# Level weights of levels 0 to 5 formed in 32-column tiles, in four banks in turn

## The chip, the cores and the metric

The kernel runs on the 8 cores of one Trainium2 chip, two cores for each of the 4 batch rows. All eight run the same program without talking to each other, and each stores one half (128 tokens) of its row. Time is device time in microseconds (us) of the slowest core. Three runs of the kernel before gave 323.06, 323.03 and 338.92 us: a median of 323.06 us.

## The reference

A decoder layer on `x` of 4 x 256 x 256: a gated slot attention, a mixture over four context experts chosen by token id, and a top-2 mixture of experts, each followed by a layer norm. The change is in the attention, which for 16 heads is a recurrence over the 256 tokens:

```python
gt = jnp.exp(g_t)
bw = b_t[:, :, None] * w_t
Sk = Sk * gt[:, :, None, :] + k_t[..., :, None] * bw[:, :, None, :]
Sv = Sv * gt[..., None] + bw[..., None] * v_t[:, :, None, :]
s = jnp.einsum('bhd,bhdm->bhm', q_t, Sk) * SCALE
a = jax.nn.softmax(s, axis=-1)
o_t = jnp.einsum('bhm,bhmd->bhd', a, Sv)
```

## The kernel before, in words

The recurrence is done in parallel form. Four groups of four heads go one after another (`body(h, ...)` on every engine, h = 0 to 3). Tokens lie in blocks of 128; a group has 4 heads x 2 blocks = 8 blocks, so a full tile is 128 x 1024. A pair of tokens (later t, earlier j) belongs to the level l at which the two fall into the right and the left half of the same aligned piece of 2^l tokens; level 0 is t = j, level 8 joins the two blocks of a head. Decay products up to the borders of the pieces are kept per level (`p_of`, `q_of`), so each level is a matmul of two scaled operands whose result is valid only where the pair belongs to the level.

A group has two halves. First come the logits, level by level, then softmax (`a_n`, transposed to `a_t`). Then comes the part that the change is about, the **level weights**: out[j, t] = sum over slots m of q_l[m, j] times a[m, t] p_l[m, t]. They fill `wd_t` (128 x 1024, earlier token on the partitions, later token along the columns), and level 8 fills `wx_t`. The output is then `wd_t` and `wx_t` times the values `vc_t` (L777, L780).

How level weights are made before, in each group:

- GpSimd (POOL) multiplies the right-half columns of `a_t` with the decays into `ap_t`, 128 x 512 for a level, in the order `W_ORDER` = 2, 3, 4, 5, 1, 6, 7, 8, with three buffers (L1549). The place in that order is called k, 1 to 8, below.
- TensorE (PE): level 0 is 8 matmuls of 128 x 128 into `SP_` (L722). Levels 2 to 5 are 8 matmuls each of a 128-column stationary tile and 64 moving columns (L753) into `TP[k % 2]`. Level 1 is a sum over partitions of ready products, split into an upper and a lower part, against a matrix of ones (L556, L557). Level 6 is 16 matmuls of 32 x 32 and level 7 is 8 of 64 x 64 (L748); level 8 is 4 of 128 x 128 (L757).
- VectorE (DVE) picks from each bank the entries that belong to the level with `copy_predicated` under a byte mask into `wd_t` (L1305 for level 0, L1317 for the others), and makes the two parts for level 1 (L1324, L1326). Level k + 1 on TensorE waits for the placing of level k - 1 (`wps`), as there are two banks.
- ScalarE (ACT) copies level 8 to `wx_t` (L1087).

The next group's work is written between these steps by hand. On TensorE `piece(8)` and `piece(9)` (decay projections) stand after level 0 and after k = 1, `piece(10)` and `piece(11)` (gate projections) and `w_norms(h + 1)` after k = 4, `diagonal(h + 1)` after k = 8. A piece waits until its bank `J[i % 2]` was read: `piece(10)` for the first decay sigmoid on ScalarE (L900). On VectorE `qk_product`, `w2_lower`, `qk1_product` and `qk_lower` stand between the placings, then `first_logits(h + 1)`. The last group (h = 3) has none of this. Each queue runs strictly in the order written.

The masks come as 128 x 576 floats and are spread over the blocks by GpSimd (`spread_mask`, L1469).

## Time and profile before

| | |
|---|---|
| median of three runs | 323.06 us |
| the profiled execution: its own time, its span on the slowest core (7) | 320.81 us, 319.0 us |
| spans of cores 0 to 7 | 318.0, 314.8, 317.1, 315.1, 317.9, 316.4, 316.0, 319.0 us |
| mean granted TensorE clock of cores 0 to 7 | 0.984, 0.989, 0.989, 0.989, 0.982, 0.982, 0.989, 0.982 |
| busy: TensorE matmul, weight load | 285.4 us (89%), 253.8 us (80%) |
| busy: VectorE, ScalarE, GpSimd | 239.6 (75%), 206.9 (65%), 164.3 us (51%) |

Busy shares are means over the span. A matmul in float32 stands in the records as two matmuls and two weight loads. Instructions overlap at their ends: the distance from one start to the next is what one costs, and its own duration is longer. The granted clock is 1.00 at 2.4 GHz and 0.50 at 1.2 GHz.

The profiled execution starts the level weights of the four groups at about 75, 136, 198 and 252 us; groups 1 and 2 repeat group 0 with the same distances, and only group 0 is shown below.

### The profile page before, as it was taken

Reading aid. Unit: us, or ns where it says so; the run is one execution under the profiler, and the core shown is the slowest. Engines: PE = TensorE matmul, PEld = TensorE weight load, DVE = VectorE, ACT = ScalarE, POOL = GpSimd, SP = SyncE. Lnnn points to the kernel's source line nnn. Section 1 sums busy time; section 2 is a strip of 40 time slices with the busy share of each in tenths; the row PEclk is TensorE's granted clock in tenths of the full one; section 3 lists DMA queues with packets and bytes.
Section 4 is the critical chain, followed back from the end, with each engine's and each line's share of the span. In section 5 each row is a group of like instructions: output and inputs, shape, how many; then the busy total and the mean of one; then the engine's idle time right before and its main releaser. Section 6 shows DMA issues by size and latency. Waiting matters only on the chain. (4 is left out here: it accounts for less than half of the span.)

```text
span 319.0 us, 5558 instructions; the slowest of 8 cores (314.8 to 319.0 us)
## 1 busy us (share of the span) xinstructions
PE 285.4 (89%) x1984; PEld 253.8 (80%) x1984; DVE 239.6 (75%) x453; ACT 206.9 (65%) x428; POOL 164.3 (51%) x140
## 2 busy tenths in 40 slices
PE   6999888999968999998799999978989788999694
PEld 5786878988947989887699998967978687888592
DVE  1488798989997799899969989998755873446462
ACT  1399989868878995596888846967994402313060
POOL 0214199654667984264788831758899381000000
PEclk9999999999999999999999999999999997999879
DMA  6958840212012121031021000017320000000000
GB/s 173 314 110 248 246 125 20 70 46 67 33 40 64 67 68 66 0 98 35 3 92 42 0 2 0 2 36 273 79 120 2 0 2 2 0 0 0 3 0 16
DMA packets 6251, 20.47 MB, mean 64 GB/s; under 512 B 832, under 2 KB 1232, under 8 KB 5968
## 3 DMA queue, kind: packets, MB, share of 16 engines
q1 hardware_dynamic: 6224, 20.12, 20.9%
q8 instruction: 16, 0.26, 0.3%
q14 instruction: 11, 0.09, 0.1%
HBM read 19.97 MB, written 0.15 MB: 63 GB/s over the span
## 5 line engine op out<-in xcount | busy, mean ns | idle before, releaser
L1147 DVE SCALAR_TENSOR_TENSOR pre<-j,taps_t,pre 128x255 f32<-128x255 f32 (+2 forms) x192 | 77.8, 472 | 14.1 <-ACT pre L886 14.1
L516 PE MATMUL j<-x_t,wts 128*128 128x256 f32 x256 | 63.3, 391 | 5.5 <-DVE pre L1147 3.5
L516 PEld LDWEIGHTS j<-x_t,wts 128*128 128x128 f32 x256 | 47.5, 194 | 14.9 <-issue 9.3
L1549 POOL TENSOR_TENSOR ap_t<-a_t,lev 128x512 f32<-128x512 f32 x28 | 37.0, 1339 | 39.2 <-ACT a_t L1081 24.9
L1529 POOL TENSOR_TENSOR s_t<-s_t,tm_t 128x512 f32<-128x512 f32 x28 | 35.9, 1281 | 19.2 <-DVE tm_t L1250 18.9
L886 ACT ACTIVATE pre<-j,taps_t 128x256 f32<-128x256 f32 x64 | 26.7, 472 | 21.3 <-PE j L516 21.3
L753 PEld LDWEIGHTS t<-ap_t,lev 128*128 128x128 f32 x256 | 29.8, 192 | 2.5 <-issue 1.6
L679 PE MATMUL s<-am_t,rt_t 128*128 128x128 f32 x224 | 30.1, 279 | 1.6 <-issue 0.6
L753 PE MATMUL t<-ap_t,lev 128*128 128x64 f32 x256 | 30.0, 274 | 1.7 <-DVE wd_t L1317 1.2
L679 PEld LDWEIGHTS s<-am_t,rt_t 128*128 128x128 f32 x224 | 27.2, 191 | 3.2 <-issue 1.5
L1250 DVE TENSOR_TENSOR tm_t<-s,lev 128x512 f32<-128x512 f32 x28 | 19.3, 691 | 13.5 <-PE s L679 13.4
L1317 DVE COPY_PREDICATED wd_t<-msk,t 128x512 f32<-128x512 uint8 (+1 forms) x28 | 24.9, 891 | 5.3 <-PE t L557 2.2
L1562 POOL TENSOR_TENSOR sm<-sm 128x2 f32<-128x2 f32 (+1 forms) x3 | 2.0, 655 | 50.0 <-DVE sm L1375 50.0
L642 PE MATMUL m<-pre,ap_t 128*128 128x128 f32 x192 | 25.5, 275 | 0.0
L642 PEld LDWEIGHTS m<-pre,ap_t 128*128 128x128 f32 x192 | 24.6, 191 | 0.9
L1506 POOL TENSOR_TENSOR lev<-lev 128x512 f32<-128x512 f32 x20 | 24.6, 1232 | 0.0
L1498 POOL TENSOR_TENSOR lev<-lev 128x512 f32<-128x512 f32 x20 | 22.7, 1135 | 3.5 <-ACT lev L1014 3.5
L1039 ACT ACTIVATE rt_t<-t 128x512 f32<-128x512 f32 x28 | 16.4, 586 | 9.7 <-PE t L658 9.7
L1047 ACT ACTIVATE a_t<-lev 128x512 f32<-128x512 f32 x24 | 15.4, 641 | 4.3 <-POOL lev L1506 2.5
L1233 DVE TENSOR_TENSOR am_t<-m,cst 128x512 f32<-128x512 f32 x24 | 16.4, 682 | 1.0 <-PE m L642 1.0
L891 ACT ACTIVATE pre<-pre 128x1024 f32<-128x1024 f32 x16 | 16.5, 1048 | 0.1
L964 ACT ACTIVATE ap_t<-pre 128x512 f32<-128x512 f32 x24 | 15.1, 631 | 1.9 <-PE m L642 1.9
(200 smaller groups left out, 600.3 us busy)
## 6 DMA issues: line engine op xcount, KB each, us to landing
wts<-in_w_proj SPq DMA_DIRECT2D x16, 512.0 KB, 4.4
wts<-in_w_mix SPq DMA_DIRECT2D x1, 2259.0 KB, 11.3
wts<-in_w_low SPq DMA_DIRECT2D x8, 256.0 KB, 4.0
beta_b<-beta_scratch SPq DMA_DIRECT2D x4, 512.0 KB, 5.6
wo_t<-in_w_o SPq DMA_DIRECT2D x4, 512.0 KB, 5.6
pre<-in_w_ctx SPq DMA_DIRECT2D x1, 1024.0 KB, 6.7
cst<-in_consts SPq DMA_DIRECT2D x1, 576.0 KB, 10.7
og_t<-in_masks SPq DMA_DIRECT2D x1, 288.0 KB, 10.0
```

The lines of the kernel that those rows point to most:

```text
L516: mm = nc.tensor.matmul(out, wts[:, o:o + P], x_t[:, c * T:(c + 1) * T], start=(c == 0), stop=(c == DC - 1))
L642: mm = nc.tensor.matmul(out[:, b * P:(b + 1) * P], left_stationary(keys, kl_t, b, l), right_of_batch(queries, b, l), start=True, stop=True)
L679: mm = nc.tensor.matmul(out[:, b * P:(b + 1) * P], buf(rt_t, l)[:, b * P:(b + 1) * P], buf(am_t, l)[:, b * P:(b + 1) * P], start=True, sto ...
L753: mm = nc.tensor.matmul(out[:, i * w2:(i + 1) * w2], q_of(par, l)[:, i * P:(i + 1) * P], ap[:, i * w2:(i + 1) * w2], start=True, stop=True)
L886: nc.scalar.activation(pt(par, which)[:, s * T:(s + 1) * T], J[i % 2][:, j * T:(j + 1) * T], ACT.Copy, scale=tap_col(h, s, which, TAPS - 1 ...
L1147: nc.vector.scalar_tensor_tensor(y[:, n:T], J[i % 2][:, j * T:(j + 1) * T - n], tap_col(h, s, which, TAPS - 1 - n), y[:, n:T], ALU.mult, A ...
L1250: nc.vector.tensor_tensor(compact(buf(tm_t, l), l), compact(SP_[l % 2][:, :], l), decay, ALU.mult).then_inc(sms, 1)
L1317: nc.vector.copy_predicated(right(wd_t[rows, :], l), compact(msk[rows, (l - 1) * HALF:l * HALF], l), compact(TP[k % 2][rows, :], l)).then_ ...
L1498: nc.gpsimd.tensor_tensor(halves(p_of(par, l), u)[:, :, 1, :], hp[:, :, 1, :], hp[:, :, 0, u - 1:u].to_broadcast([P, N // (2 * u), u]), AL ...
L1506: nc.gpsimd.tensor_tensor(halves(q_of(par, l), u)[:, :, 0, :], halves(qv, u)[:, :, 0, :], hp[:, :, 1, u - 1:u].to_broadcast([P, N // (2 * ...
L1529: nc.gpsimd.tensor_tensor(dst, dst, src, ALU.add).then_inc(sas, 1)
L1549: nc.gpsimd.tensor_tensor(compact(ap_t[:, k % APS * HALF:(k % APS + 1) * HALF], l), right(a_t[:, :], l), factor, ALU.mult).then_inc(aps, 1)
```

## The change

Levels 0 to 5 join only tokens within an aligned piece of 32, so their weights lie in 32 x 32 squares on the diagonal of each block. The change computes just these squares. For each block and each of its four pieces q, one matmul takes 32 stationary columns and writes partitions 32q to 32q + 31: 32 matmuls a level, with 32 moving columns for level 0 and 16 for levels 1 to 5. The results are compact (128 x 256 and 128 x 128). Level 1 becomes a level like the others. The banks go round four (`WB`).

VectorE selects level 0 by a product with a diagonal mask and levels 1 to 5 by `copy_predicated`, all into a compact tile `ws_t` (128 x 256), and then places it by four copies of 32 partitions into `wd_t`. Level 6 is still 16 matmuls of 32 x 32, now with compact output, and two copies on VectorE place it. Level 7 has its old shapes and is placed by ScalarE. The two-part split for level 1 goes, and so does the spreading of the masks on GpSimd (the masks come as 128 x 640 bytes). The level-0 matmuls now wait for both halves of `a_t` before the first one. The second half of `diagonal(h + 1)` waits for ScalarE's copy of level 8, whose bank it now shares.

TensorE in a group, at the level weights, first before (L722, L753, L556/L557 t, L748, L757 are levels 0; 2 to 5; 1; 6 and 7; 8. L520 are the pieces of the next group):

```order
L722 MATMUL s<-a_t,bw_t 128x128 x8
L520 MATMUL j<-f_t,wts 128x256 x2
L753 MATMUL t<-ap_t,lev 128x64 x8
L520 MATMUL j<-f_t,wts 128x256 x2
L753 MATMUL t<-ap_t,lev 128x64 x24
L520 MATMUL j<-g_t,wts 128x256 x4
```

and now (L729 is the new helper for levels 0 to 5):

```order
L729 MATMUL s<-a_t,bw_t 32x32 x32
L524 MATMUL j<-f_t,wts 128x256 x2
L729 MATMUL s<-ap_t,lev 32x16 x32
L524 MATMUL j<-f_t,wts 128x256 x2
L729 MATMUL t<-ap_t,lev 32x16 x64
L729 MATMUL s<-ap_t,lev 32x16 x32
L524 MATMUL j<-g_t,wts 128x256 x4
```

Nothing changed places; each level has 32 small matmuls for 8 larger ones. After `w_norms` level 1 follows, which was two matmuls:

```order
L729 MATMUL s<-ap_t,bw_t 32x16 x32
L755 MATMUL t<-ap_t,lev 32x32 x16
L760 MATMUL t<-ap_t,lev 64x64 x8
L764 MATMUL s<-ap_t,lev 128x128 x4
```

VectorE in a group from k = 3 on, before:

```order
L1324 CAST hi_t<-ap_t 128x512
L1326 TENSOR_TENSOR lo_t<-ap_t,hi_t 128x512
L1317 COPY_PREDICATED wd_t<-msk,t 128x64x8
L1180 TENSOR_TENSOR lo_t<-rt_t,hi_t 128x1024
L1317 COPY_PREDICATED wd_t<-msk,t 128x32x16
L1174 TENSOR_TENSOR am_t<-pre 128x512
L1317 COPY_PREDICATED wd_t<-msk,t 128x512
L1317 COPY_PREDICATED wd_t<-msk,t 128x16x32
L1184 TENSOR_TENSOR lo_t<-tm_t,hi_t 128x1024
L1317 COPY_PREDICATED wd_t<-msk,t 64x8x64
```

and now:

```order
L1322 COPY_PREDICATED ws_t<-msk,t 128x16x8
L1190 TENSOR_TENSOR lo_t<-rt_t,hi_t 128x1024
L1322 COPY_PREDICATED ws_t<-msk,s 128x8x16
L1184 TENSOR_TENSOR am_t<-pre 128x512
L1322 COPY_PREDICATED ws_t<-msk,s 128x128
L1333 COPY wd_t<-ws_t 32x8x32 x4
L1338 COPY wd_t<-t 32x8x32 x2
L1194 TENSOR_TENSOR lo_t<-tm_t,hi_t 128x1024
```

`qk_lower` (before L1184, now L1194), for which `diagonal(h + 1)` on TensorE waits, still stands behind all placings but the one of level 7.

The diff, cut:

```diff
 W_ORDER = (2, 3, 4, 5, 1, 6, 7, 8)
-W_ONE = W_ORDER.index(1) + 1
+W_SMALL = 5
+TS = 32
...
+    WB = [SP_[0], SP_[1], TP[0], TP[1], SP_[0], SP_[1], TP[0], TP[1], SP_[1]]
...
             for half in range(2):
+                if half and h > 0:
+                    pe.wait_ge(wxs, h)
                 cols = slice(half * HC, (half + 1) * HC)
                 mm = sum_slots(SP_[half][:, :], hi_t[:, cols], lo_t[:, cols])
...
-            for half in range(2):
-                pe.wait_ge(ats[half], h + 1)
-                for i in range(4 * half, 4 * half + 4):
-                    mm = nc.tensor.matmul(SP_[half][:, i % 4 * P:(i % 4 + 1) * P], bw_t[:, i * P:(i + 1) * P],
-                                          a_t[:, i * P:(i + 1) * P], start=True, stop=True)
-            mm.then_inc(w_d, 1)
+            def near_tiles(bank, stationary, moving, width):
+                for i in range(NBLK):
+                    for q in range(P // TS):
+                        n = i * (P // TS) + q
+                        mm = nc.tensor.matmul(bank[q * TS:(q + 1) * TS, i * width:(i + 1) * width],
+                                              stationary[:, n * TS:(n + 1) * TS], moving[:, n * width:(n + 1) * width],
+                                              start=True, stop=True)
+                return mm
+
+            pe.wait_ge(ats[0], h + 1)
+            pe.wait_ge(ats[1], h + 1)
+            near_tiles(WB[0], bw_t, a_t, TS).then_inc(w_d, 1)
             piece(2 * T_G)
...
-                if l == 1:
-                    pe.wait_ge(pz_l, h + 1)
-                else:
-                    pe.wait_ge(aps, 8 * h + k)
-                if k <= 2:
+                pe.wait_ge(aps, 8 * h + k)
+                if k in (2, 3):
                     pe.wait_ge(mxs, 2 * h + 2)
-                else:
-                    pe.wait_ge(wps, 8 * h + k - 1)
-                out = TP[k % 2]
+                elif 4 <= k <= 7:
+                    pe.wait_ge(wsl, 6 * h + k - 3)
+                elif k == 8:
+                    pe.wait_ge(wsl, 6 * h + 6)
+                out = WB[k]
...
+                if l <= W_SMALL:
+                    mm = near_tiles(out, q_of(par, l), ap, TS // 2)
...
-            pe.wait_ge(wps, 8 * h + 8)
+            pe.wait_ge(wps, 4 * (h + 1))
+            pe.wait_ge(w6s, 2 * (h + 1))
+            pe.wait_ge(w7s, h + 1)
             pe.wait_ge(wxs, h + 1)
...
+            act.wait_ge(w_d, 9 * h + 8)
+            nc.scalar.activation(wd_t[0:P // 2, :].rearrange("p (i t) -> p i t", t=P)[:, :, P // 2:P],
+                                 WB[7][0:P // 2, :].rearrange("p (i t) -> p i t", t=P // 2), ACT.Copy).then_inc(w7s, 1)
             act.wait_ge(w_d, 9 * h + 9)
...
-                nc.vector.copy_predicated(right(wd_t[rows, :], l), compact(msk[rows, (l - 1) * HALF:l * HALF], l),
-                                          compact(TP[k % 2][rows, :], l)).then_inc(wps, 1)
+                nc.vector.copy_predicated(right(ws_t[:, :], l), compact(msk[:, (l - 1) * TR:l * TR], l),
+                                          compact(WB[k][:, 0:TR], l)).then_inc(wsl, 1)
...
-                if k == 2:
-                    pair = ap_t[:, W_ONE % APS * HALF:(W_ONE % APS + 1) * HALF]
-                    dve.wait_ge(aps, 8 * h + W_ONE)
-                    nc.vector.tensor_copy(hi_t[:, N:], pair).then_inc(pz_h, 1)
-                    dve.wait_ge(pz_h, h + 1)
-                    nc.vector.tensor_tensor(lo_t[:, N:], pair, hi_t[:, N:].bitcast(F32), ALU.subtract).then_inc(pz_l, 1)
...
+            dve.wait_ge(wsl, 6 * h + 6)
+            for q in range(P // TS):
+                rows = slice(q * TS, (q + 1) * TS)
+                nc.vector.tensor_copy(tiles(wd_t[rows, :], P)[:, :, q * TS:(q + 1) * TS],
+                                      tiles(ws_t[rows, :], TS)).then_inc(wps, 1)
+            next_weights(h, 7)
+            for o in range(0, P, 2 * TS):
+                rows = slice(o, o + TS)
+                nc.vector.tensor_copy(tiles(wd_t[rows, :], P)[:, :, o + TS:o + 2 * TS],
+                                      tiles(WB[6][rows, 0:NBLK * TS], TS)).then_inc(w6s, 1)
+            if not last:
+                qk_lower(h + 1)
```

## Rows read from the trace of the kernel before

**Rows 1.** Spans and mean granted clock of cores
```profile
core 0: 318.0 us, clock 0.984
...
core 7: 319.0 us, clock 0.982
```

**Rows 2.** Groups by form, TensorE: line, stationary and moving shapes, records, busy us, mean ns
```profile
L753 PE MATMUL t<-ap_t,lev 128*128 128x64 f32 x256 | 30.0, 274 | 1.7 <-DVE wd_t L1317 1.2 <-POOL ap_t L1549 0.5
...
L748 PE MATMUL t<-ap_t,lev 128*64 128x64 f32 x64 | 5.3, 246 | 3.3 <-DVE wd_t L1317 3.3
...
L748 PE MATMUL t<-ap_t,lev 128*32 128x32 f32 x128 | 3.2, 208 | 0.1
```

**Rows 3.** Timeline, TensorE, core 7, group 0: start, length in us, records, idle before
```profile
82.83 3.76 PE L753 MATMUL t<-ap_t,lev 128*128 128x64 f32 x32 [0.41 <-DVE wd_t L1317]
86.42 1.95 PE L520 MATMUL j<-g_t,wts 128*128 128x256 f32 x8
89.27 0.47 PE L556 MATMUL m<-hi_t,ones_r 128*128 128x512 f32 x1 [0.90 <-DVE lo_t L1180]
...
90.49 0.39 PE L557 MATMUL t<-lo_t,ones_r 128*128 128x512 f32 x1
...
92.44 1.12 PE L748 MATMUL t<-ap_t,lev 128*64 128x64 f32 x16 [0.93 <-DVE wd_t L1317]
...
95.78 0.47 PE L556 MATMUL s<-hi_t,ones_r 128*128 128x512 f32 x1 [1.14 <-DVE lo_t L1184]
```

**Rows 4.** Timeline, ScalarE, core 7, group 0
```profile
75.17 0.60 ACT L1081 ACTIVATE a_t<-m 128x512 f32<-128x512 f32 x1 [0.42 <-PE m L713]
...
85.06 1.08 ACT L900 ACTIVATE pre<-j 128x512 f32<-128x512 f32 x2
```

**Rows 5.** Timeline, VectorE, core 7, group 0
```profile
90.99 2.09 DVE L1317 COPY_PREDICATED wd_t<-msk,t 128x512 f32<-128x512 uint8 x2 [0.66 <-PE t L557]
92.96 2.68 DVE L1184 TENSOR_TENSOR lo_t<-tm_t,hi_t 128x1024 fp32r<-128x1024 f32 x1
```

**Rows 6.** Groups by form, VectorE: the placings, the split for level 1, a 128 x 256 copy
```profile
L1317 DVE COPY_PREDICATED wd_t<-msk,t 128x512 f32<-128x512 uint8 x24 | 22.0, 917 | 3.9 <-PE t L557 2.2 <-PE t L753 1.4
...
L1326 DVE TENSOR_TENSOR lo_t<-ap_t,hi_t 128x512 fp32r<-128x512 f32 x4 | 6.7, 1682 | 0.1
...
L1424 DVE COPY rt_t<-s 128x256 f32<-128x256 f32 x1 | 0.4, 424 | 1.4 <-PE s L850 1.4
```

**Rows 7.** Timeline, GpSimd, core 7: the products of group 0 and of group 3
```profile
75.91 5.24 POOL L1549 TENSOR_TENSOR ap_t<-a_t,lev 128x512 f32<-128x512 f32 x4 [6.34 <-ACT a_t L1081]
...
252.58 5.19 POOL L1549 TENSOR_TENSOR ap_t<-a_t,lev 128x512 f32<-128x512 f32 x4 [5.53 <-ACT a_t L1081]
```

**Rows 8.** Timeline, TensorE, core 7, group 3
```profile
251.64 2.02 PE L722 MATMUL s<-a_t,bw_t 128*128 128x128 f32 x16
...
264.63 1.94 PE L748 MATMUL t<-ap_t,lev 128*64 128x64 f32 x16 [0.45 <-DVE wd_t L1317]
...
268.46 0.68 PE L777 MATMUL m<-vc_t,wd_t 128*128 128x128 f32 x4 [0.78 <-ACT wx_t L1087]
```

**Rows 9.** Timeline, TensorE, core 0, group 3
```profile
251.92 2.02 PE L722 MATMUL s<-a_t,bw_t 128*128 128x128 f32 x16
...
262.73 0.70 PE L748 MATMUL t<-ap_t,lev 128*32 128x32 f32 x32 [0.45 <-DVE wd_t L1317]
...
267.07 0.68 PE L777 MATMUL m<-vc_t,wd_t 128*128 128x128 f32 x4 [0.78 <-ACT wx_t L1087]
```

**Rows 10.** Windows, core 7: stretch, length, PE busy (records), granted clock, DMA share, GB/s
```profile
85.00:95.00 10.00, 7.81 (x85) 1.00 0.09 28
...
263.20:266.50 3.30, 2.85 (x49) 0.50 0.00 0
...
297.50:300.80 3.30, 0.54 (x3) 0.99 0.00 0
300.80:307.20 6.40, 6.22 (x28) 0.50 0.00 1
```

More of the change, by code:

```diff
@@ L451, in _ @@
             load_kind(0, which)
-        sp.dma_start(og_t[:, 0:M_BLOCK], a["masks"]).then_inc(d_msk, 16)
+        sp.dma_start(msk[:, :], a["masks"]).then_inc(d_msk, 16)
         for which in (T_S, T_V):
@@ L736, in body @@
-                out = TP[k % 2]
+                pe.wait_ge(aps, 8 * h + k)
+                if k in (2, 3):
+                    pe.wait_ge(mxs, 2 * h + 2)
+                elif 4 <= k <= 7:
[3 more added lines that the diff above has]
+                out = WB[k]
                 ap = ap_t[:, k % APS * HALF:(k % APS + 1) * HALF]
                 w2 = HALF // NBLK
-                if l == 1:
-                    mm = sum_slots(out[:, :], hi_t[:, N:], lo_t[:, N:])
-                    mm.then_inc(w_d, 1)
-                    continue
@@ L744, in body @@
-                if l in (LEVELS - 2, LEVELS - 1):
-                    u = 1 << (l - 1)
-                    for i in range(NBLK):
-                        for o in range(0, w2, u):
-                            mm = nc.tensor.matmul(out[2 * o:2 * o + u, i * w2 + o:i * w2 + o + u],
-                                                  q_of(par, l)[:, i * P + 2 * o:i * P + 2 * o + u],
-                                                  ap[:, i * w2 + o:i * w2 + o + u], start=True, stop=True)
-                elif l < LEVELS:
+                if l <= W_SMALL:
+                    mm = near_tiles(out, q_of(par, l), ap, TS // 2)
+                elif l == 6:
+                    for i in range(NBLK):
+                        for o in range(0, w2, TS):
+                            mm = nc.tensor.matmul(out[2 * o:2 * o + TS, i * TS:(i + 1) * TS],
+                                                  q_of(par, l)[:, i * P + 2 * o:i * P + 2 * o + TS],
+                                                  ap[:, i * w2 + o:i * w2 + o + TS], start=True, stop=True)
+                elif l == 7:
@@ L752, in body @@
                     for i in range(NBLK):
-                        mm = nc.tensor.matmul(out[:, i * w2:(i + 1) * w2], q_of(par, l)[:, i * P:(i + 1) * P],
+                        mm = nc.tensor.matmul(out[0:w2, i * w2:(i + 1) * w2], q_of(par, l)[:, i * P:i * P + w2],
                                               ap[:, i * w2:(i + 1) * w2], start=True, stop=True)
@@ L1330, in body @@
                     qk1_product(h + 1, nxt)
-                elif k == 6 and not last:
-                    qk_lower(h + 1)
+            dve.wait_ge(wsl, 6 * h + 6)
[10 more added lines that the diff above has]
+                qk_lower(h + 1)
             if not last:
@@ L1614 @@
                             axis=1).astype(np.float32)
+    diag = (t[:, None] % TS == np.arange(TS)[None]).astype(np.float32)
+    consts = np.concatenate([consts, diag], axis=1)
     masks = []
-    for l in range(1, LEVELS):
+    for l in range(1, W_SMALL + 1):
         h = 1 << l - 1
-        r = t[(t // h) % 2 == 1]
-        m = (t[:, None] // (2 * h) == r[None] // (2 * h)) & ((t[:, None] // h) % 2 == 0)
-        masks.append(m)
-    masks = np.concatenate(masks + [np.eye(P)], axis=1).astype(np.float32)
+        r = t[(t // h) % 2 == 1][:TS // 2]
+        j = t % TS
+        m = (j[:, None] // (2 * h) == r[None] // (2 * h)) & ((j[:, None] // h) % 2 == 0)
+        masks.append(np.tile(m, (1, NBLK)))
+    masks = np.concatenate(masks, axis=1).astype(np.uint8)
     same = {
```

55 lines of the change are left out of this document (19 added, 36 removed).

## The prediction

> **What bounds the kernel now.** I read the spans first: the slowest core, 7, needs 319.0 us, core 0 needs 318.0 [rows 1], and the whole profiled execution took 320.81 us. The median of the runs shown is 323.06 us, 2.2 us above that execution; I work out a difference in spans and take it off the median. TensorE is busy for 89% of the span, so it is the first suspect, and the forms say what its level weights cost [rows 2]. The timeline of group 0 then shows that TensorE is nearly but not fully the bound there: it waits 0.41 us for a placing, 0.90 us for VectorE's `lo_t` ahead of `w_norms` (89.27), 0.93 us for a placing ahead of level 7, and 1.14 us for `qk_lower` ahead of `diagonal` (95.78) [rows 3]. In between the other engines run strings of their own: ScalarE reaches the first decay sigmoid at 85.06 without a pause [rows 4], and GpSimd makes four products in 5.24 us, 1.3 us each [rows 7]. In group 3, without pieces of a next group, the path goes through the level weights and ScalarE's copy of level 8 to the outputs (L777) [rows 8, 9].
>
> **The price of a small matmul.** Every old level of 2 to 5 is 16 records at about 115 ns, 1.85 us (32 records in 3.76 us less the tail of one) [rows 3]; level 0 is 2.02 us less its tail [rows 8], 1.8. The nearest row to the new form is level 6: 32 records of 32 stationary columns in 0.70 us; less the last one's own 0.21 us that is 0.49 us for 31 distances, 16 ns each [rows 2, 9]. It stands after a wait, and there two column tiles alternate. Level 7, always in one tile, needs about 60 ns a record of 64 columns (1.12 us less 0.25, over 15) [rows 2, 3]. Bounds for the new form: if four tiles share what one tile of half the columns would need, 30/4 = 8 ns; if they don't overlap, 30 ns. I take 16 ns, the same stationary shape, so 64 records are 1.05 us a level (0.5 to 1.95). A page's rule puts it higher: the Trainium skill, "TensorE: Matmul & The Clock Gate", section "LDWEIGHTS (loading the stationary operand)", has a weight load cost its columns over 1.2 GHz; that gives 27 ns a record and 1.7 us a level. By it the level 6 just read would have taken 0.83 us and not 0.49, so the trace disagrees where tiles alternate; the rule agrees with the 115 and 60 ns of the wider ones.
>
> **The edits, in group 0, at full clock.** Level 0 now waits for both halves of `a_t`, ScalarE's at 75.17 + 0.60 = 75.8 [rows 4], so it runs 75.8 to 76.9. A piece is half of the 8 records of 1.95 us, 0.87 us [rows 3]: to 77.8. k = 1 (its product is there at about 77.4 [rows 7]) to 78.8, piece to 79.7, k = 2 to 4 to 82.9. Before, that point was 86.4. But `piece(10)` waits for ScalarE to have read its bank: 85.06 + 0.6 = 85.65 [rows 4], and nothing of the change hurries ScalarE there. So of 3.5 us gained, 2.8 turn into a **new wait of TensorE**, and 0.75 are left. From there: two pieces to 87.4; `w_norms` no longer waits, as VectorE has lost the split (1.68 us [rows 6] and its cast) and makes placings of a quarter of the columns. Its four matmuls cost 0.24 each, five distances from 89.27 to 90.49 [rows 3]: to 88.4 instead of 90.2. k = 5 is level 1, formerly two such matmuls (0.5 us), now 1.05: to 89.4, k = 6 0.5, k = 7 1.0 without its wait, k = 8 0.9 (four 128 x 128 matmuls at the 115 ns of a record): to 91.9 instead of 94.5.
>
> `diagonal` however waits for `qk_lower` on VectorE, which stands behind the placings. Its old string: placings of 917 ns mean for 512 columns [rows 5, 6], `qk_lower` from 92.96, 2.68 us long [rows 5], so 95.64. New: a `copy_predicated` of 128 columns, a quarter of the columns of 0.7 to 1.0 us plus a fixed part, estimated 0.3 us; after k = 5 one of these, then six copies of 256 elements. The nearest row is 0.42 us [rows 6], of which some 0.08 overlaps: 6 x 0.34 = 2.0 us as an upper bound; the four that don't read PSUM may take 0.28, which gives 1.7. That ends between 91.6 and 92.0, and `qk_lower` of 2.0 to 2.6 us at about 94.3. Thus 1.4 us a group (1.0 to 1.7) reach `diagonal`, the outputs and the next group, 4.2 us for three groups. The new wait of the second half of `diagonal` costs nothing: ScalarE, 1.9 us ahead of its old place and with one 0.6 us copy more, has done both copies by 93.5. If that cover failed, it would cost what is missing, 0.6 us at most. The compact selects of level 0 and the placing of level 7 on ScalarE also lie beside matmuls. The masks' transfer and spreading lie at the start, where nothing on TensorE waits for them; nothing.
>
> **Group 3.** The products set the pace: 252.58 + 8 x 1.3 = 263.0 [rows 7], then level 8 (0.9) and ScalarE's copy (0.75 with its signals): L777 at 264.7, 13.1 us behind the start of level 0. Before it was 16.8 on core 7 [rows 8] and 15.15 on core 0 [rows 9], gains of 3.7 and 2.0. Core 7's extra is the clock: from 263.2 to 266.5 it had 0.50 (1.2 GHz) [rows 10], and level 7 took 1.94 us instead of 1.12.
>
> **The full-clock sum.** Core 0: 318.0 - 4.2 - 2.0 = 311.8. Core 7: 319.0 - 4.2 - 3.7 = 311.1. The slowest goes from 319.0 to 311.8: 7.2 us, 315.9 us.
>
> **The clock is what I put against it.** In 297.5 to 300.8 TensorE was busy for 0.54 us of 3.30, and then had 0.50 for 6.4 us [rows 10]. In group 3 core 7 fell with waits of under 1 us between weak stretches; core 0, with the same program, did not. The new wait of 2.8 us in groups 0 to 2 is of the first kind, with short small matmuls ahead of it. A low stretch of 3.3 us costs half of it, 1.65, of which some 0.35 falls into the wait itself: 1.3 us a group, leaving 0.1. In group 3 a level at half clock is 2.1 us against products of 1.3; 3.3 us hold 1.6 such levels, so 1.3 us lost: core 0 gains 0.7, core 7 gains 2.4. Core 0: 318.0 - 0.3 - 0.7 = 317.0, core 7 316.3: 2.0 us, 321.1 us. Of the cores that end last one group in three escapes about every second time (half of 1.3): **320.4 us**. This is my forecast; its own range is 318 to 322.
>
> **Rivals.**
> 1. *The clock holds*: 315.9 us (314.5 to 317 with the bounds above). For it: with waits of 0.9 and 1.1 us core 7 kept 1.00 from 85 to 95 us [rows 10]. Against: the new wait is 2.5 times as long.
> 2. *Small matmuls don't overlap* (30 ns, 2.0 us a level): `piece(10)` would come at 87.5 instead of 86.42, level 1 costs 1.5 more, and behind it the VectorE string ends at 96.7: 1.1 us lost a group, 0.7 on core 0 in group 3: 318.0 + 4.0 = 322.0, 3.0 us slower, 326.1 us. Against: 16 ns after a wait in rows 9. The page's 27 ns would give nearly this, some 325.
> 3. *Slower through the clock*: the low stretch lasts 6.4 us, as in rows 10, not 3.3, and a second one follows the small matmuls of k = 5 to 7 and covers `diagonal` and the outputs. Then a group has 1.55 + 1.65 more, -1.4 + 1.3 + 3.2 = +3.1; group 3 at half clock throughout (five levels of 2.1, then 1.06, 1.94, 1.13, copy) is 18.0 us, 2.9 more on core 0: 318.0 + 9.3 + 2.9 = 330.2, 334.3 us. It decides from the point where the clock falls a second time in a group. With one of the two extra stretches it is some 327. For it: core 7 fell during dense 128 x 64 matmuls and waits of 0.9. Against: behind the new wait 2.7 us of wide matmuls follow.
> 4. *The change doesn't bite*: 323. The order of both queues speaks against it.
>
> **Chances.** Forecast 0.41, rival 1 0.25, rival 2 0.12, rival 3 0.20 (half of it over 2%), rival 4 0.02. What a measurement can tell from no change is 2%, 6.5 us, so below 316.6 or above 329.5. Rival 1 with most of its range is faster: 0.23. Slower 0.11, within 2% 0.66. Leaving out the full rival 3 and the fast end of rival 1, the range is 315 to 328 us.
>
> **What would show it.** Price: the 64 records of L729 within 1.05 us plus a tail; 2.0 would be rival 2. Wait: TensorE idle ahead of L524 (`g_t`) for 2.8 us, released by ScalarE's sigmoid. Clock: windows of about 84 to 92 us at 0.50 on most cores and mean clocks of about 0.97; 0.98 or more would be rival 1, below 0.95 rival 3. VectorE: `qk_lower` about 1.4 us earlier against the group's start. Group 3: 13 to 14.5 us from level 0 to L786. Wrong altogether would be the forecast if ScalarE's string moved, as the 2.8 us would then be gained or lost with it.

## The result and the profile after

The change made the kernel slower. Ten runs of it gave a median of 349.51 us (337.18 to 367.68), against 323.04 us (319.65 to 355.26) before. Every comparison here leaves out disturbed executions, in which one die ran slower than the other or the time lay far above the fastest (eight of these ten), and every reading of the profiled one leaves out its cores 6 and 7 from 290 us on. The ratio of the rest is **1.0535**, with a 95% interval of 1.0429 to 1.0641; those of the change took 337.2 and 341.2 us, and one beside the ten 338.1. The forecast was 320.4 us, a little faster than before, with a range of 315 to 328: the kernel moved the other way, and out of the range.

The profiled execution took 340.4 us. Spans and clock of the cores that answer to [rows 1], from the view of the cores:

```profile
core 0: 332.4 us, clock 0.912
...
core 7: 338.6 us, clock 0.889
```

The mean clock fell from 0.98 to between 0.90 and 0.92 on cores 0 to 5. TensorE's timeline on core 7 in group 0 is the counterpart of [rows 3]. Columns: start, length in us, instruction, records, and in brackets the idle time before it and what ended it.

```profile
73.41 0.75 PE L729 MATMUL s<-a_t,bw_t 128*32 128x32 f32 x64 [0.78 <-ACT a_t L1088]
...
78.82 0.71 PE L729 MATMUL s<-ap_t,lev 128*32 128x16 f32 x63
82.24 0.20 PE L729 MATMUL s<-ap_t,lev 128*32 128x16 f32 x1 [2.71 <-issue]
83.30 3.28 PE L524 MATMUL j<-g_t,wts 128*128 128x256 f32 x8 [0.86 <-ACT pre L909]
...
90.08 1.16 PE L764 MATMUL s<-ap_t,lev 128*128 128x128 f32 x8
96.05 0.76 PE L560 MATMUL s<-hi_t,ones_r 128*128 128x512 f32 x1 [4.81 <-DVE lo_t L1194]
...
97.89 1.05 PE L786 MATMUL m<-vc_t,wd_t 128*128 128x128 f32 x4
```

Three things are to be seen. The small levels are cheap: 64 records in 0.75 us for one level, where in [rows 3] two levels of 16 records each took 3.76 us. Then TensorE stands still from 79.5 to 83.3 us, but for one record: first for "issue", time in which nothing in the profile holds it, then for ScalarE. And the wait ahead of `diagonal` (L560) has grown from 1.14 us [rows 3] to 4.81. Two stretches run at half clock: the projections (L524) take 3.28 us instead of 1.95, and the outputs (L786) 1.05 for four instead of 0.61. The windows, counterpart of [rows 10] (stretch, length, PE busy with records, weight loads, VectorE, ScalarE, GpSimd, granted clock, DMA share, GB/s), show the two:

```profile
84.00:86.00 2.00, 2.00 (x7) 1.56 (x6) 1.06 (x1) 0.84 (x2) 0.51 (x1) 0.50 0.03 8
86.00:88.00 2.00, 2.00 (x32) 1.36 (x34) 0.00 (x0) 0.95 (x3) 0.00 (x0) 0.70 0.23 24
88.00:94.00 6.00, 3.24 (x117) 2.94 (x104) 5.21 (x6) 5.97 (x10) 4.67 (x3) 1.00 0.22 72
94.00:100.00 6.00, 3.95 (x14) 3.60 (x15) 4.86 (x7) 0.57 (x2) 2.88 (x2) 0.50 0.17 57
```

What `diagonal` waits for is in VectorE's timeline of the same stretch (counterpart of [rows 5]), and GpSimd's below it:

```profile
88.64 0.45 DVE L1322 COPY_PREDICATED ws_t<-msk,s 128x128 f32<-128x128 uint8 x1 [3.57 <-PE s L729]
89.11 4.64 DVE L1333 COPY wd_t<-ws_t 32x256 f32<-32x256 f32 x4
93.78 0.87 DVE L1338 COPY wd_t<-t 32x256 f32<-32x256 f32 x2
94.68 1.23 DVE L1194 TENSOR_TENSOR lo_t<-tm_t,hi_t 128x1024 fp32r<-128x1024 f32 x1
```

```profile
88.61 1.26 POOL L1542 TENSOR_TENSOR ap_t<-a_t,lev 128x512 f32<-128x512 f32 x1 [4.10 <-PE s L729]
89.84 2.39 POOL L1477 TENSOR_TENSOR pre<-pre,beta_b 128x1024 f32<-128x1024 f32 x1
92.20 1.08 POOL L1494 TENSOR_TENSOR lev<-pre 128x512 f32<-128x512 f32 x1
```

The four copies out of `ws_t` take 4.64 us, where the sum had put 1.1 to 1.4. The whole of it lies beside an uninterrupted string of GpSimd, and it ends 0.5 us behind that string. The same 4.64 stands in groups 1 and 2.

**Where the time went.** From TensorE's timeline of all eight cores I took four points in each group: T, the start of the transposes ahead of the level weights (L719; L713 before); N, the first matmul of level 0; D, the first of `diagonal`; O, the first output matmul. The end is the start of TensorE's last string (L885; L876 before). N to D is of group 0. These are medians over the cores (for the end of the change over cores 0 to 5), in us:

| kernel | T to N | N to D | T to O, group 0 | O to next T | group 0, 1, 2 (T to T) | T to O, group 3 | O to end |
|---|---|---|---|---|---|---|---|
| before | 1.5 | 20.6 | 23.1 | 37.7 | 60.8, 62.2, 53.1 | 17.0 | 41.8 |
| after | 2.2 | 22.6 | 26.7 | 38.9 | 65.7, 66.8, 57.3 | 18.3 | 44.2 |

So each of three groups is 4.2 to 4.9 us longer, in group 0 3.6 of them up to the outputs and 1.2 in what follows, which begins at half clock; group 3 loses 1.3 and the end 2.4. In group 3 half clock lasts from 263.5 to 284.5 us on core 0, and its four pairs of output groups (L786, L789) start 1.28 us apart instead of 0.67, which is about the 2.4.

### The profile page after: what moved, and what is told of

It reads as the page before. It is cut to its first block and busy times, and to the rows that moved or that the text cites. A ratio compares the mean times of both kernels' runs of the same rounds, so it can differ in the third digit from the quotient of the medians.

```text
span 338.6 us, 7962 instructions; the slowest of 8 cores (330.4 to 338.6 us)
## 1 busy us (share of the span) xinstructions
PE 284.5 (84%) x3192; PEld 249.1 (74%) x3192; DVE 231.1 (68%) x457; ACT 208.5 (62%) x432; POOL 162.4 (48%) x132
## 3 DMA queue, kind: packets, MB, share of 16 engines
q1 hardware_dynamic: 6224, 19.92, 18.3%
## 5 line engine op out<-in xcount | busy, mean ns | idle before, releaser
L520 PE MATMUL j<-x_t,wts 128*128 128x256 f32 x256 | 61.6, 383 | 4.8 <-DVE pre L1157 3.2
L1542 POOL TENSOR_TENSOR ap_t<-a_t,lev 128x512 f32<-128x512 f32 x28 | 41.6, 1513 | 37.7 <-ACT a_t L1088 25.5
L520 PEld LDWEIGHTS j<-x_t,wts 128*128 128x128 f32 x256 | 46.4, 190 | 13.7 <-issue 8.4
L895 ACT ACTIVATE pre<-j,taps_t 128x256 f32<-128x256 f32 x64 | 26.7, 472 | 19.2 <-PE j L520 19.2
L1494 POOL TENSOR_TENSOR lev<-lev 128x512 f32<-128x512 f32 x20 | 22.8, 1141 | 12.6 <-ACT lev L1021 12.6
L1107 ACT ACTIVATE a_t<-m 128x128 f32<-128x128 f32 x32 | 8.4, 278 | 24.0 <-PE m L789 24.0
L1477 POOL TENSOR_TENSOR pre<-pre,beta_b 128x1024 f32<-128x1024 f32 x4 | 9.6, 2400 | 21.4 <-DMA beta_b<-beta_scratch 21.4
L560 PE MATMUL s<-hi_t,ones_r 128*128 128x512 f32 x12 | 7.0, 580 | 14.6 <-DVE lo_t L1194 14.4
L1054 ACT ACTIVATE a_t<-lev 128x512 f32<-128x512 f32 x24 | 15.4, 642 | 4.4 <-POOL lev L1502 2.6
L1502 POOL TENSOR_TENSOR lev<-bw_t,pre 128x512 f32<-128x512 f32 x4 | 7.6, 1889 | 21.0 <-DVE bw_t L1204 21.0
```

What stands on the lines that cost most here:

```text
L520: mm = nc.tensor.matmul(out, wts[:, o:o + P], x_t[:, c * T:(c + 1) * T], start=(c == 0), stop=(c == DC - 1))
L895: nc.scalar.activation(pt(par, which)[:, s * T:(s + 1) * T], J[i % 2][:, j * T:(j + 1) * T], ACT.Copy, scale=tap_col(h, s, which, TAPS - 1 ...
L1494: nc.gpsimd.tensor_tensor(halves(p_of(par, l), u)[:, :, 1, :], hp[:, :, 1, :], hp[:, :, 0, u - 1:u].to_broadcast([P, N // (2 * u), u]), AL ...
L1502: nc.gpsimd.tensor_tensor(halves(q_of(par, l), u)[:, :, 0, :], halves(qv, u)[:, :, 0, :], hp[:, :, 1, u - 1:u].to_broadcast([P, N // (2 * ...
L1542: nc.gpsimd.tensor_tensor(compact(ap_t[:, k % APS * HALF:(k % APS + 1) * HALF], l), right(a_t[:, :], l), p_right(par, l), ALU.mult).then_i ...
```

## The experiments

**Theory 1**: the four copies are held by GpSimd's work; the wait at `diagonal` and the second low stretch follow from them. **Theory 2**: the small matmuls and the first wait cost by themselves, through the clock. All times are device times, ratios are against the kernel before on the same chip, whose median there was 321.2 to 324.5 us. Stretches at half clock are counted in windows of 0.5 us, on every core.

### Small tiles alone

The kernel before, with levels 2 to 5 in 32-column tiles that write to the old places, so no compact tile and no copies:

```diff
-                        mm = nc.tensor.matmul(out[:, i * w2:(i + 1) * w2], q_of(par, l)[:, i * P:(i + 1) * P],
-                                              ap[:, i * w2:(i + 1) * w2], start=True, stop=True)
+                        for q in range(4):
+                            c = i * w2 + q * 16
+                            mm = nc.tensor.matmul(out[q * 32:(q + 1) * 32, c:c + 16],
+                                                  q_of(par, l)[:, i * P + q * 32:i * P + (q + 1) * 32],
+                                                  ap[:, c:c + 16], start=True, stop=True)
```

> The kernel before, with only the matmuls of levels 2 to 5 in 32-column tiles, written into the columns of the old layout; VectorE's old full-width placings, the split for level 1 and the two banks stay. Theory 1 (what costs the time in the changed kernel are the four copies from ws_t to wd_t on VectorE, which last as long as GpSimd is busy, 4.64 us a group, and let diagonal wait 4.8 us and the clock fall): no copies here, so 319 to 325 us, TensorE still waits for placings, and no wait over 3 us ahead of diagonal. Theory 2 (small matmuls and the first wait, for ScalarE's sigmoid, lower the clock by themselves): mean clocks near 0.92 as in the changed kernel, 330 us or more.

Measured: 329.68 us, ratio 1.0256 (1.0184 to 1.0329), clock 0.93 to 0.96. TensorE, core 4, group 0:

```profile
86.95 1.49 PE L755 MATMUL t<-ap_t,lev 128*32 128x16 f32 x128 [2.88 <-DVE wd_t L1320]
88.98 3.55 PE L520 MATMUL j<-g_t,wts 128*128 128x256 f32 x8 [0.55 <-ACT pre L903]
```

The fast matmuls bring nothing, since TensorE then waits for a placing and for ScalarE, and the projections behind the waits run at half clock. Groups 0 to 2 are 1.2 us longer each, and group 3 takes 20.7 us from T to O instead of 17.0. Each of groups 0 to 2 has a low stretch ahead of `diagonal` and none over the outputs; `diagonal` waits 1.13 us here, as before. The time lies between the two theories, and theory 2 holds for a part: cheaper matmuls alone lose 2.6%.

### The four copies on ScalarE

```diff
-            dve.wait_ge(wsl, 6 * h + 6)
-            for q in range(P // TS):
-                rows = slice(q * TS, (q + 1) * TS)
-                nc.vector.tensor_copy(tiles(wd_t[rows, :], P)[:, :, q * TS:(q + 1) * TS],
-                                      tiles(ws_t[rows, :], TS)).then_inc(wps, 1)
...
             nc.scalar.activation(wx_t[:, :], WB[8][:, :], ACT.Copy).then_inc(wxs, 1)
+            act.wait_ge(wsl, 6 * h + 6)
+            for q in range(P // TS):
+                rows = slice(q * TS, (q + 1) * TS)
+                nc.scalar.activation(wd_t[rows, :].rearrange("p (i t) -> p i t", t=P)[:, :, q * TS:(q + 1) * TS],
+                                     ws_t[rows, :].rearrange("p (i t) -> p i t", t=TS), ACT.Copy).then_inc(wps, 1)
```

> The changed kernel with the four copies of ws_t to wd_t on ScalarE, behind its copy of level 8, instead of on VectorE. Theory 1: qk_lower ends some 3.5 us earlier in groups 0 to 2, the wait ahead of diagonal falls from 4.8 us to about 1, the second low-clock stretch of a group goes: 320 to 328 us. Theory 2: the wait goes but the clock stays low: 333 us or more.

Measured: 332.9 us (330.7 to 334.4, four runs; the two that count took 330.7 and 331.6, 3% above the kernel before). ScalarE does them in 1.71 us, 0.41 each though GpSimd works beside, and the wait ahead of `diagonal` falls from 4.81 to 2.2 us. ScalarE on core 5, TensorE on core 0:

```profile
97.22 1.71 ACT L1101 ACTIVATE wd_t<-ws_t 32x256 f32<-32x256 f32 x4
```

```profile
93.41 0.47 PE L560 MATMUL s<-hi_t,ones_r 128*128 128x512 f32 x1 [2.18 <-DVE lo_t L1199]
...
95.38 1.06 PE L786 MATMUL m<-vc_t,wd_t 128*128 128x128 f32 x4
```

The wait shrank as theory 1 said, but the second low stretch did not go. It lasts 3.4 us instead of 6.8 and covers outputs on 7 of the 8 cores in group 0, 7 in group 1 and 2 in group 2, where the change has it on all 8 in each; core 5 is the one without it in group 0. From O to the next T are 38.9 us in group 0, as many as in the change (before: 37.7). So it came behind a wait of 2.2 us too. The projections still take 3.75 us. The time lies between the 320 to 328 of theory 1 and the 333 of theory 2.

### GpSimd's next work behind the copies

```diff
             if not last:
+                pool.wait_ge(wps, 4 * (h + 1))
                 w_beta(h + 1, 1 - par)
```

> The changed kernel, where GpSimd's product of the next group's w and beta waits for the four copies. Theory 1: the copies now lie only beside the last product of ap_t (1.3 us) and take some 2 us together instead of 4.64: the wait ahead of diagonal falls from 4.8 to about 2.5 us; 326 to 334 us. Theory 2 (or if the copies are slow by themselves): the copies still take 4 us or more, 337 us or more.

Measured: 336.71 us (334.15 to 358.4, four runs; the two that count took 334.15 and 336.64). VectorE, core 7:

```profile
91.32 1.86 DVE L1333 COPY wd_t<-ws_t 32x256 f32<-32x256 f32 x4
93.21 0.86 DVE L1338 COPY wd_t<-t 32x256 f32<-32x256 f32 x2
94.10 2.58 DVE L1194 TENSOR_TENSOR lo_t<-tm_t,hi_t 128x1024 fp32r<-128x1024 f32 x1
```

The copies fall from 4.64 to 1.86 us; one still stands beside GpSimd's last product (90.81 to 92.08) and takes 1.27 us, the shortest 0.28. But `qk_lower` (L1194) now falls on GpSimd's moved work and takes 2.58 us instead of 1.23, much as before the change (2.68 [rows 5]). The hold moved to another instruction: the wait ahead of `diagonal` is still 3.40 us, and the time stayed above the 326 to 334 us that I had expected.

### The copies read PSUM

```diff
-                                      tiles(ws_t[rows, :], TS)).then_inc(wps, 1)
+                                      tiles(WB[4][rows, 0:NBLK * TS], TS)).then_inc(wps, 1)
```

The kernel places the unmasked results of level 5, so `wd_t` does not hold the reference's values.

> The changed kernel, where the four copies read the PSUM bank of level 5 instead of ws_t, so that wd_t gets other values than it should. If what holds the copies is that both their sides are in SBUF while GpSimd works, each takes about 0.42 us and all four 1.4 us, and the time falls below 330 us. If it is the write to SBUF, the 32 partitions or the strided pattern, they still take 4.6 us, and the time stays near 338 us.

Measured: 326.23 us, one run, 1.6% above the median of the kernel before. VectorE by form, core 5, and below it the same form in the changed kernel, core 7 (busy us, mean ns, idle before):

```profile
L1333 DVE COPY wd_t<-s 32x256 f32<-32x256 f32 x16 | 6.7, 421 | 0.5
```

```profile
L1333 DVE COPY wd_t<-ws_t 32x256 f32<-32x256 f32 x16 | 15.8, 986 | 0.5
```

0.42 us each beside the same GpSimd work, and the wait ahead of `diagonal` 2.19 us. So VectorE's copies are held only when both sides lie in SBUF. The second low stretch is there here too, on 7, 5 and 4 of the 8 cores in groups 0 to 2. The Trainium skill, "SBUF — State Buffer", section "Who interferes with whom", says that a VectorE `copy` can run in a mode that takes the port pair shared with GpSimd for the whole instruction, that an instruction with two SBUF inputs contends with a GpSimd instruction that reads SBUF, and that whoever comes second is fully blocked. The runs agree with it: a copy took 0.28 us alone, up to 2.33 beside GpSimd, whose L1477 there lasts 2.39 (shortest, median and longest in ns in the row below, of the change); and `qk_lower`, with two SBUF inputs, 1.23 us alone and 2.58 beside GpSimd.

```profile
L1333 DVE COPY wd_t<-ws_t x16: 283/908/2330, 89.1 to 276.0; 32x256 f32<-32x256 f32 x16
```

### A merge in PSUM, a version with the reference's values

```diff
-    ws_t = sbuf("ws_t", NBLK * TS)
+    ws_t = SP_[0][:, 0:NBLK * TS]
-    WB = [SP_[0], SP_[1], TP[0], TP[1], SP_[0], SP_[1], TP[0], TP[1], SP_[1]]
+    WB = [SP_[0], SP_[1], TP[0], TP[1], SP_[1], TP[0], TP[1], SP_[1], TP[0]]
...
-                elif 4 <= k <= 7:
-                    pe.wait_ge(wsl, 6 * h + k - 3)
-                elif k == 8:
-                    pe.wait_ge(wsl, 6 * h + 6)
+                elif k >= 4:
+                    pe.wait_ge(wsl, 6 * h + k - 2)
```

> The change, but the near weights are masked and merged in place in the left half of one PSUM bank that no matmul of this stage writes (the levels take the three others in turn), so that the four copies read PSUM; all values are the reference's. Theory 1 (four copies from SBUF to SBUF beside GpSimd's products are what is held): copies of 0.4 to 0.5 us each, 2.2 us ahead of the diagonal product, one low-clock stretch a group instead of two, 324 to 329 us, as the kernel whose copies read PSUM but another bank. Rival (merging in PSUM costs VectorE more for each level, or the bank turn of three makes TensorE wait): 330 to 336 us with waits ahead of the levels for ws_t.

Measured: 330.77 us, ratio 1.0234 (1.0139 to 1.0330), clock 0.90 to 0.93. That is 2.9% less than the change (1.0535 / 1.0234 = 1.029), which I take for the price of the copies; with them on ScalarE it comes to some 2%, with the kernel of one run to 3.7%. What is left, 2.3%, is not theirs. The time lies in the range of the rival, but TensorE waits for no merge ahead of the levels. What theory 1 had wrong is the clock: `diagonal` waits 2.2 us as expected, and the second low stretch still follows on 6, 8 and 5 of the 8 cores in groups 0 to 2.

### Half the records

Each matmul takes 64 stationary columns instead of 32, for two pieces at once. Half of the merged weights are then products of the wrong pieces, and the values are not the reference's.

```diff
-                    for q in range(P // TS):
+                    for q in range(0, P // TS, 2):
...
-                        mm = nc.tensor.matmul(bank[q * TS:(q + 1) * TS, i * width:(i + 1) * width],
-                                              stationary[:, n * TS:(n + 1) * TS], moving[:, n * width:(n + 1) * width],
+                        mm = nc.tensor.matmul(bank[q * TS:(q + 2) * TS, i * width:(i + 1) * width],
+                                              stationary[:, n * TS:(n + 2) * TS], moving[:, n * width:(n + 1) * width],
```

> The same with half the matmul records: 16 of 64 stationary columns for a level instead of 32 of 32, so half of the merged near weights are of other products (values are not the reference's). If the idle time called issue inside the bursts is the supply of instructions: the 2.7 us ahead of the last record of the fourth level goes, and in group 3 the 0.3, 1.9 and 1.1 us go, so about 3 us of group 3; in groups 0 to 2 the wait for ScalarE's sigmoid (end at 86.4 us) stays. 321 to 324 us if the clock still falls. If the records themselves set it by their 8.6 ns: only 0.35 us a level less, the stalls stay, 325 to 327 us. If the clock falls because of the small matmuls rather than the idle time: 317 to 320 us.

Measured: 329.75 us, ratio 1.0204 (1.0087 to 1.0322), no difference from the last within the interval; clock 0.90 to 0.94. TensorE, core 1, group 0:

```profile
83.67 1.09 PE L729 MATMUL s<-ap_t,lev 128*64 128x16 f32 x32
87.44 3.14 PE L524 MATMUL j<-g_t,wts 128*128 128x256 f32 x8 [2.68 <-ACT pre L907]
```

The "issue" gaps are gone in all groups, and the instruction queue moved 19 packets instead of 25 (16 before). The wait is still there, now put down to ScalarE's sigmoid. So in groups 0 to 2 the gap cost nothing; ScalarE ends the wait either way, 9.9 us behind N with and without it. I had expected 321 to 324 us for this case: that missed. A 64-column tile costs more, (1.09 - 0.22) / 31 = 28 ns, so a level takes 1.09 us instead of 0.75, and from T to O group 3 takes 18.0 us (18.3 with all records).

### Matmuls that nobody reads in the waits

```diff
+                if last and k <= 6 or k in (2, 3):
+                    keep_warm(5, out=MP[0])
+                elif k == 4:
+                    keep_warm(12, out=MP[0])
...
+                pe.wait_ge(sgd, 4 * (h + 2))
+                keep_warm(14, out=J[1])
                 diagonal(h + 1)
```

The first on the merge in PSUM, with five more behind level 0 of the last group; the second (without these and the last two lines) on the kernel with small tiles alone.

> The same as the first with matmuls of the identity that nobody reads put into the waits: 5 after the second and third level, 12 after the fourth (ahead of the wait for the sigmoid), 14 ahead of the diagonal product, and in group 3 5 after each level. Each 128x128 takes 0.13 us at full clock. If what remains of the loss is the clock (the eight projections 3.75 us instead of 1.95, the norms 2.6 instead of 1.5, group 3 from 260 us on at half clock): about 3 us in each of three groups and 3 in group 3 come back, 314 to 319 us, mean clock 0.97 or more, faster than before. If the supply of instructions holds these too: the issue gap appears among the dummies, the piece starts later than 86.4 us, the clock falls anyway, 325 to 330 us.

> The kernel with only small tiles for levels 2 to 5 (329.7 us, no new layout), with the same dummy matmuls after the levels (none ahead of the diagonal product). If the clock is what the small tiles cost: 321 to 324 us, clock 0.97 or more. If they cost by their number and stalls: 328 to 331 us.

Measured: 330.55 us, ratio 1.0219 (1.0129 to 1.0309), and 330.58 us, ratio 1.0213 (1.0125 to 1.0302). The mean clock rose to 0.96 to 0.99 in both, and the time stayed, where I had expected 314 to 319 and 321 to 324. Read alone, this says that the clock doesn't matter. The timeline of the first, core 7, says otherwise:

```profile
78.70 0.75 PE L729 MATMUL s<-a_t,bw_t 128*32 128x32 f32 x64 [0.78 <-ACT a_t L1094]
...
87.64 2.94 PE L533 MATMUL m<-cst 128*128 128x128 f32 x24
90.42 1.89 PE L524 MATMUL j<-g_t,wts 128*128 128x256 f32 x8
...
96.46 3.29 PE L533 MATMUL j<-cst 128*128 128x128 f32 x28
```

Each dummy is two records, 28 in 3.29 us, so 0.235 us and not 0.13 as I had counted. The projections are at full clock (1.89) but begin 11.7 us after N instead of 9.9, and the dummies reach up to `diagonal`. I had filled the waits and 1.8 us more. In the second kernel the projections begin 14.0 us after N instead of 10.6 (group 0). It was not run with fewer dummies, so what the clock costs it stays open.

### The dummies fitted to the waits

3, 3 and 9 of them after k = 2, 3 and 4, 2 after each level of group 3, and 8 ahead of `diagonal` (17 on the change as it is, whose wait there is longer). The second of the three kernels also starts level 0's first four blocks after `ats[0]` alone, as before the change:

```diff
             pe.wait_ge(ats[0], h + 1)
+            near_tiles(WB[0], bw_t, a_t, TS, range(0, 4))
             pe.wait_ge(ats[1], h + 1)
-            near_tiles(WB[0], bw_t, a_t, TS).then_inc(w_d, 1)
+            near_tiles(WB[0], bw_t, a_t, TS, range(4, NBLK)).then_inc(w_d, 1)
```

> Merge in PSUM with fewer dummy matmuls: in the last run each was two records and took 0.235 us, not 0.13, so the eight projections began 11.7 us after the first near tile instead of 9.9, the diagonal product stood behind the last dummies, and in group 3 GpSimd waited 0.5 to 1.4 us for a free part of its ring. Now 3, 3 and 9 of them after the second, third and fourth level, 8 ahead of the diagonal product, 2 after each level of group 3. If the clock, the instruction gaps and my own dummies were all that stood in the way: the projections at 9.9 us after the first near tile at full clock, the diagonal product at 18.5 to 19 us after it (20.6 before), group 3 as before, so 1 to 1.6 us less in each of three groups and 0.7 more in each of four for the wait for both halves: 319 to 322 us, same as before or a little faster. Rival (what is left is VectorE's string of small copies, not TensorE): diagonal product at 20.5 us or later again, 325 to 328 us.

> The same, with the first four blocks of the near weights started when the first half of the transposed probabilities is copied, as in the kernel before; the change had put both waits ahead of all. If that wait is on the path, the first near tile comes 1.5 us after the transposes' start instead of 2.2, and the time falls by 0.7 us in each of four groups: 2 to 3 us under the last run, 316 to 320 us. If ScalarE and VectorE set the stage: no difference (within 0.5 us).

> The change as it is, with fitted dummies (3, 3, 9, then 17 ahead of the diagonal product, 2 after each level of group 3) and nothing else. Clock theory with copies: the first wait's low clock goes, and with it the half clock over diagonal product and outputs, but the four copies still take 4.6 us, so it stands 2.8 us in each of three groups behind the merge with fitted dummies: 328 to 332 us, clock 0.97. If the copies matter only through the clock: 321 to 324 us. If the clock does not matter: 334 us or more.

Measured, in this order: 320.99 us, ratio 0.9986 (0.9943 to 1.0028); 319.96 us, ratio 0.9958 (0.9918 to 0.9999); 330.14 us, ratio 1.0297 (1.0212 to 1.0381). Clocks 0.96 to 0.99 in all three. With two earlier results this makes a square of ratios:

| | without dummies | with fitted dummies |
|---|---|---|
| copies from SBUF | 1.0535 | 1.0297 |
| merge in PSUM | 1.0234 | 0.9986 |

The copies cost 2.9% without and 3.1% with dummies, the low clock 2.3% and 2.5%: two causes, some 10 and 8 us, which add up and together are the whole loss. (The ratios have intervals of 0.4 to 1.1% to either side; "low clock" is what the dummies gave back.) With dummies the copies take the same 4.64 us as without (core 0):

```profile
89.73 4.64 DVE L1343 COPY wd_t<-ws_t 32x256 f32<-32x256 f32 x4
```

The same line and the two behind it in the merge with dummies (core 0), where `diagonal` waits 0.41 us:

```profile
88.76 1.77 DVE L1341 COPY wd_t<-s 32x256 f32<-32x256 f32 x4
90.56 0.87 DVE L1346 COPY wd_t<-t 32x256 f32<-32x256 f32 x2
91.46 1.62 DVE L1202 TENSOR_TENSOR lo_t<-tm_t,hi_t 128x1024 fp32r<-128x1024 f32 x1
```

The split first wait brings N 0.7 us forward and D by nothing (the table below): in groups 0 to 2 it is not on the path. In group 3 O comes 0.6 us earlier. The 1 us between the two medians lies within the intervals.

### Level 1 ahead of the last two pieces

```diff
-                if k == 4:
+                if k == 5:
                     piece(2 * T_S)
                     piece(2 * T_S + 1)
```

with 3, 3, 3 and 4 dummies after k = 2 to 5, on the version with the split wait.

> The last version with the merge (fitted dummies, split first wait), and level 1's near weights formed ahead of the last two projection pieces instead of behind them and the norms; dummies 3, 3, 3 and 4 instead of 3, 3, 9. In the last run VectorE waited 3.1 us for that level (90.2 us), and its copies, and behind them the split for the diagonal product, began 0.3 us later. Now level 1 is merged behind VectorE's product that ends at 87.1 us; the copies end at 89 us; the split then waits for ScalarE's part, which ended at 90.5 us and waits itself for the norms: split done at 92.2 instead of 94.9 us, and the diagonal product's second half then waits for ScalarE's copy of the cross weights (94.1 us). So 1.0 to 1.6 us less in each of three groups: 314 to 317.5 us, 1 to 2% faster than before. Rival (ScalarE's string after the norms, logarithms and copies to 94.1 us, sets the stage by itself): at most 0.5 us a group, 318 to 320 us.

Measured: 322.81 us, ratio 0.9984 (0.9945 to 1.0022): no faster, where I had expected 1 to 2%. The points of the last kernels, as in the table above:

| kernel | T to N | N to D | T to O, group 0 | O to next T | group 0, 1, 2 (T to T) | T to O, group 3 | O to end |
|---|---|---|---|---|---|---|---|
| change, fitted dummies | 2.2 | 22.1 | 25.4 | 37.6 | 63.0, 63.7, 55.9 | 19.0 | 41.7 |
| merge | 2.2 | 20.5 | 23.8 | 39.1 | 62.4, 63.9, 54.7 | 18.3 | 44.0 |
| merge, fitted dummies | 2.2 | 19.5 | 22.7 | 37.7 | 60.4, 61.6, 52.9 | 18.0 | 41.5 |
| the same, split wait | 1.5 | 20.3 | 22.8 | 37.7 | 60.5, 62.1, 52.6 | 17.4 | 41.7 |
| the same, level 1 early | 1.5 | 19.5 | 22.0 | 38.5 | 60.4, 60.8, 53.6 | 18.0 | 41.8 |

In group 0 D does come 0.8 us earlier, and the stretch from the outputs to the next group is 0.8 longer. Group 1 is 1.3 us shorter, group 2 1.0 longer, and group 3 0.6 longer from T to O. VectorE behind `qk_lower`, core 1:

```profile
88.53 1.22 DVE L1201 TENSOR_TENSOR lo_t<-tm_t,hi_t 128x1024 fp32r<-128x1024 f32 x1
92.72 1.23 DVE L1211 TENSOR_TENSOR bw_t<-pre,rt_t 128x1024 f32<-128x1024 f32 x1 [2.97 <-ACT rt_t L957]
```

`qk_lower` ends at 89.7 us, and then VectorE waits 3 us for ScalarE, whose logarithms, copies and exponentials follow the norms without a pause. That fits the rival of the expectation: once TensorE and VectorE are ahead, ScalarE's string sets the group. It is read from this wait alone; no run moved ScalarE's work, and groups 1 to 3 are not explained by it. In the version before it, the 0.3 us gained ahead of the outputs still reached the next group. No version beat the kernel before by 2%; the best, the merge with dummies and the split wait, is 0.4% faster at an interval that just leaves out no change.

## Why the prediction was wrong

- **The price of a small matmul** was taken at 16 ns (bounds 8 and 30). Measured: (0.75 - 0.2) / 63 = 8.7 ns. Four column tiles overlap; the low bound was right, rival 2 (30 ns) was not. Nor do the 27 ns agree with it that are estimated from the Trainium skill, "TensorE: Matmul & The Clock Gate", section "LDWEIGHTS (loading the stationary operand)", by which a weight load takes its columns over 1.2 GHz. This error was on the good side and brought nothing, for the next reason.
- **The first wait.** `piece(10)` was put 9.85 us behind level 0 (85.65 less 75.8) and came 9.89 behind it (83.30 less 73.41). The condition that would have overturned all, that ScalarE's string moves, did not occur: its sigmoid came 9.2 us behind level 0, forecast 9.3. The wait was 3.6 us and not 2.8; as the matmuls were cheaper, 2.71 of them are called issue. I had not foreseen that kind; half the records took it away and the time stayed.
- **The six copies** are the first step that failed. They were bounded at 2.0 us from a row of a copy out of PSUM [rows 6], with a guess that the four out of SBUF would be quicker. The two out of PSUM took 0.87 us, near the forecast. The four out of SBUF took 4.64. I had looked at what VectorE and TensorE do there but not at GpSimd, which in this very stretch makes the last product and `w_beta` (L1477); the rows that I had read of it [rows 7] end with its first four products. The row of `qk_lower` with 2.68 us [rows 5], twice its undisturbed 1.23, already showed such a hold, and I took it for its price. So `diagonal` came 2.0 us later behind level 0, not 1.4 earlier.
- **The clock** is the second. One low stretch of 3.3 us a group was forecast, at 1.3 us; the first was about that long on most cores, and missing on four of eight in group 2. The second, over `diagonal` and the outputs, was rival 3, which gave 334.3 us against 337 to 341 measured; its chance of 0.20, half of it slower by over 2%, was too low. The forecast itself has TensorE idle ahead of `diagonal`, from 91.9 to 94.3 us, and put that wait at nothing for the clock. The three kernels whose copies are not held have just this wait, 2.2 us, and the stretch follows in 51 of 72 cases (three kernels, eight cores, groups 0 to 2). With a wait of 1.13 us, in the kernel before and with small tiles alone, and with dummies it follows in none. So most of it would have come with the copies priced rightly; the held copies made it longer, and present on every core. From O to the next T of group 0 it costs 1.2 us with the held copies and 1.2 to 1.4 without.
- **Group 3** was to be set by GpSimd's products, and to take 2.0 us less than before on core 0 at full clock, 0.7 less with the low clock. From T to O it took 1.3 more there. Level 0 starts 0.9 us later behind T, as it waits for both halves, so the 15.5 us from level 0 (forecast 13.1 or 14.4, 15.15 before [rows 9]) hide a part of that. The products took 10.6 us, 263.84 to 274.48, 10.4 expected. But the stage was at half clock throughout, as in rival 3; behind the products level 7 stopped 0.81 us for issue and ran at half clock, as did level 8 (2.08 instead of 1.16). Rival 3's 18.0 was too long, since it counted the small levels at the doubled 16 ns; its own terms also add up to 15.4 only, or 17.5 with level 0.
- **Right:** `w_norms` no longer waited for VectorE, the second half of `diagonal` never for ScalarE, the start cost nothing, and matmul time saved in the burst turned into a wait.
- **The sum.** Forecast for a group -1.4 + 1.3 us; measured +4.2 to 4.9. Of the 17 us lost, about 10 are the term of the copies and 8 the clock, from the square of ratios.

## What to carry over

Price a copy by where its operands lie and by what the neighbour engine does at that moment: a SBUF to SBUF copy on VectorE of 0.28 us cost up to 2.3 beside GpSimd, one out of PSUM 0.42 in both cases. When a change makes TensorE's work shorter and the waits around it stay, count the half clock of the work behind the wait as part of its price; and do so for every wait in the sum, also for those that stay as forecast: here the half clock followed waits of 2.2 us in two cases of three. When dummies are used to test that, measure the dummy first, because filling past the wait hides the answer. Look at every core before a stretch is called gone: in one experiment the slowest core was the only one of eight without it. Ask which engine is next in line before more is done: here no version took more than 0.4 us off group 0.
